# Float32 expert weights gathered with a cast in the gather, and half of the first FFN's shared units between its tiles

## What was changed

Both expert weight matrices come as one float32 input `w`, and the gather of the tiles reads it and casts to bfloat16 on the way. The bfloat16 copy, the 32 casts and the wait for them are gone. The first FFN keeps 64 units with its logits and 64 with its routing, and puts the other 128 between its tiles, ending 14 tiles ahead of the last; in both FFNs the units of a step now stand between M1 and M2.

```diff
-CASTS_AFTER = {5: 2, 7: 6, 9: 2, 11: 6, 13: 2, 15: 5}
...
-    casts = [("CAST", i) for i in range(32)]
...
-        if f == 0:
-            for u in rest:
-                unit(u)
-            rest = []
-        assert not casts
...
         n, done = len(rest), 0
+        steps = NTL - 14 if f == 0 else NTL
         for s in range(NTL):
             plan.append(("M1", f, s))
...
-            while done < n * (2 * s + 1) // (2 * NTL):
+            while done < min(n, n * (s + 1) // steps):
                 unit(rest[done])
                 done += 1
             plan.append(("M2", f, s))
             if s + NST < NTL:
                 plan.append(("WG", f, s + NST))
-            while done < n * (2 * s + 2) // (2 * NTL):
-                unit(rest[done])
-                done += 1
-            if f == 0 and s == NTL // 2:
+            if f == 0 and s == NTL - 11:
                 plan.append(("WK",))
                 plan.append(("WV",))
...
-    plan.extend(casts[:9])
-    del casts[:9]
...
-    w1_in = din("w1", (E * 128, NDK * H))
-    w2_in = din("w2", (E * 128, 2 * D))
+    w_in = din("w", (E * 128, NDK * H + 2 * D))
...
-                elif k == "CAST":
-                    r, h = (it[1] // 2) * 512, it[1] % 2
-                    e.dma_start(out=wbf[r:r + 512, h * 2048:h * 2048 + 2048],
-                                in_=(w2_in if h else w1_in)[r:r + 512, :]).then_inc(d_cast, 16)
...
-                        e.wait_ge(d_cast, 16 * 32)
...
-                    e.indirect_dma_start(out=ws[j % NST], out_offset=None, in_=wbf,
+                    e.indirect_dma_start(out=ws[j % NST], out_offset=None, in_=w_in,
```

More of the change, by code:

```diff
@@ L87, in unit @@
                 plan.append(("SW", gb))
-                for _ in range(CASTS_AFTER.get(gb, 0)):
-                    plan.append(casts.pop(0))
     def route(f):
@@ L221, in build_nc @@
     x_out = nc.dram_tensor("out", [S, D], F32, kind="ExternalOutput").ap()
-    wbf = nc.dram_tensor("wbf", [E * 128, NDK * H + 2 * D], BF16, kind="Internal").ap()
     u_dram = nc.dram_tensor("u_dram", [S, D], BF16, kind="Internal").ap()
@@ L310, in build_nc @@
     d_sw = [sem(f"d_sw{i}") for i in range(NSW)]
-    d_cast, d_u = sem("d_cast"), [sem(f"d_u{i}") for i in range(3)]
+    d_u = [sem(f"d_u{i}") for i in range(3)]
     d_xg = [sem(f"d_xg{i}") for i in range(3)]
@@ L1070 @@
         wr=rows(L0_ffn_router_w), rb=f32(L0_ffn_router_b).reshape(1, E),
-        w1=f32(f32(L0_ffn_w1).reshape(E, NDK, 128, H).transpose(0, 2, 1, 3).reshape(E * 128, NDK * H)),
-        w2=f32(f32(L0_ffn_w2).reshape(E, 2, 128, D).transpose(0, 2, 1, 3).reshape(E * 128, 2 * D)),
+        w=f32(np.concatenate([f32(L0_ffn_w1).reshape(E, NDK, 128, H).transpose(0, 2, 1, 3).reshape(E * 128, NDK * H),
+                              f32(L0_ffn_w2).reshape(E, 2, 128, D).transpose(0, 2, 1, 3).reshape(E * 128, 2 * D)], axis=1)),
         b1=f32(L0_ffn_b1),
```

## The program it belongs to

```python
x = x + 0.5 * ffn(layernorm(x))        # S=2048 tokens a core, D=1024
x = x + attention(layernorm(x))        # 64 landmarks
x = x + 0.5 * ffn(layernorm(x))        # the same weights again

def ffn(x):                            # E=64 experts, top 8, H=256
    probs = softmax(x @ router_w + router_b)
    tw, ti = top_k(probs, 8); tw = tw / sum(tw)
    routed = sum over the 8 experts e of a token: tw * (silu(x @ w1[e] + b1[e]) @ w2[e] + b2[e])
    shared = sum over 2 shared MLPs: silu(x @ sw1 + sb1) @ sw2 + sb2      # hidden 2048
    return routed + shared
```

## Baseline

| what | value |
|---|---|
| time, median of 3 runs | 3854.99 us (3770.82 to 3899.11) |
| profiled execution: time, span of the slowest core | 3755.67 us, 3754.1 us |
| from the start to 300 us (layer norm, logits, 64 units): DMA share, PE busy | 0.94, 146.23 us |
| 300 to 565 us (routing of the first FFN, 64 units): DMA share, PE busy | 0.89, 173.73 us |
| routing of the second FFN with 64 units, by the chain of waits | 2389.48 to 2582.09 us |
| HBM read, written | 858.40 MB, 284.16 MB |
| in the second FFN's tiles, one tile and one unit, by the chain | 4.67 us, of it 0.63 us ScalarE's silu |

### One profiled run, no edit

How to read it: one execution, slowest core, us unless ns; L and a number is a source line. 1 busy time by engine, 2 the same in 40 slices (tenths; PEclk the granted TensorE clock), 3 DMA queues, 4 the chain that set the end, 5 groups by cost and what they waited for, 6 DMA issues and landing times.

```text
span 3754.1 us, 52031 instructions; the slowest of 8 cores (3679.1 to 3754.1 us)
## 1 busy us (share of the span) xinstructions
PE 2342.0 (62%) x17734; PEld 1352.1 (36%) x17734; DVE 1385.0 (37%) x1952; ACT 978.4 (26%) x1685; POOL 1129.3 (30%) x1095
## 2 busy tenths in 40 slices
PE   1667669396666466661017975766888798799300
PEld 0333324144444344440012433323554455556100
DVE  2323521013222233335872244542333233233567
ACT  0221211013333333330011233222333343344100
POOL 1000000004444344446640000002444344344566
PEclk9878989699888888885558986888999999999655
DMA  9989969997788856668960111006778777666799
GB/s 185 114 97 121 98 94 113 123 126 253 258 278 264 252 191 212 206 224 268 283 204 1 23 34 54 4 0 162 260 245 245 231 236 208 196 224 217 252 314 316
DMA packets 209607, 674.57 MB, mean 180 GB/s; under 512 B 64939, under 2 KB 65515, under 8 KB 188240
## 3 DMA queue, kind: packets, MB, share of 16 engines
q0 software_dynamic: 144672, 445.13, 52.5%
q1 hardware_dynamic: 64688, 226.11, 16.2%
HBM read 858.40 MB, written 284.16 MB: 304 GB/s over the span
## 4 chain that ended last, share of the span: by engine, by line
PE 47%; DMA 26%; issue 11%; DVE 7%; ACT 5%; POOL 2%; another core or an unknown queue 1%; ACTq 0%; DVEq 0%; SPq 0%; POOLq 0%
PE p L478 43%; DMA arena<-wbf,widx 15%; DMA arena<-y_dram,sidx 5%; PE p L492 4%; DMA arena<-sw 3%; ACT arena L742 2%; DVE st L810 1%; DVE x_sb L974 1%; DMA u_dram<-arena 1%; POOL arena L453 1%; DMA sb_sb<-sb 1%; POOL arena L430 1%; DVE arena L941 1%; ACT uT L706 1%
## 5 line engine op out<-in xcount | busy, mean ns | idle before, releaser
L478 PE MATMUL p<-arena 128*128 128x128 bf16 (+5 forms) x10392 | 1382.9, 290 | 652.0 <-ACT arena L742 226.9
L478 PEld LDWEIGHTS p<-arena 128*128 128x128 bf16 (+2 forms) x10392 | 791.9, 103 | 1230.0 <-issue 853.1
L965 DVE COPY arena<-p 128x512 f32<-128x512 f32 x764 | 494.5, 685 | 1058.9 <-PE p L478 933.1
L492 PE MATMUL p<-cbf_sb,arena 128*128 128x128 bf16 x3440 | 303.7, 239 | 459.6 <-DVE arena L834 392.8
L430 POOL DMA_INDIRECT arena<-u_dram,tidx x382 | 382.4, 1001 | 679.1 <-PE p L492 617.6
L442 POOL DMA_INDIRECT arena<-wbf,widx x382 | 378.7, 991 | 489.9 <-PE p L478 187.8
L478 PE MATMUL p<-uT,arena 128*128 128x512 bf16 x2048 | 483.1, 390 | 21.4 <-DMA arena<-sw 18.3
L742 ACT ACTIVATE arena<-p,b1sel 128x128 bf16<-128x128 f32 x764 | 239.0, 364 | 926.4 <-PE p L478 875.7
L956 DVE SCALAR_TENSOR_TENSOR x_sb<-p,x_sb 128x512 f32<-128x512 f32 x256 | 176.3, 691 | 700.3 <-PE p L478 695.0
L492 PEld LDWEIGHTS p<-cbf_sb,arena 128*128 128x128 bf16 x3440 | 244.0, 108 | 475.3 <-issue 475.0
L734 ACT COPY arena<-p 128x1024 bf16<-128x1024 bf16 x382 | 386.7, 1012 | 81.1 <-PE p L492 72.5
(11 more groups left out here) (103 smaller groups left out, 699.2 us busy)
## 6 DMA issues: line engine op xcount, KB each, us to landing
y_dram<-arena SPq DMA_DIRECT2D x382, 512.0 KB
wbf<-w POOLq DMA_DIRECT2D x32, 2048.0 KB, 94.4
arena<-sw POOLq DMA_DIRECT2D x32, 1024.0 KB, 15.4
x_sb<-x SPq DMA_DIRECT2D x4, 2048.0 KB, 46.3
u_dram<-arena SPq DMA_DIRECT2D x32, 256.0 KB, 2.1
out<-x_sb SPq DMA_DIRECT2D x16, 512.0 KB, 8.3
arena<-u_dram,tidx POOLq DMA_INDIRECT x382
arena<-wbf,widx POOLq DMA_INDIRECT x382
```

The source lines that it names most:

```text
L478: return e.matmul(out=out, lhsT=lhsT, rhs=rhs, start=start, stop=stop, skip_group_check=True)
L492: ins = e.transpose(out=dst[:, dk * 128:dk * 128 + 128], in_=src[:, dk * n:dk * n + n], identity=idn)
L965: e.tensor_copy(out=yt[n % 3][:, dc * 512:dc * 512 + 512], in_=p01[:, dc * 512:dc * 512 + 512]).then_inc(dve_y, 1)
```

## Measured

The kernel now needs 2.6% more time.

The change made the kernel slower: 3890.34 us median of 4 runs (3874.96 to 4040.26) against 3826.81 us of 4 runs before (3770.82 to 3899.11). The ratio is 1.0265 with a 95% interval of 1.0189 to 1.0341, so the slowdown is clear of zero, while the interval reaches to either side of 2%. The profiled execution took 3874.96 us, its span 3873.4 us on core 3, which was the slowest core before as well (3754.1 us), so that the two traces can be set against each other core for core. Line 456 is now the matmuls, 420 the weight gathers, 431 the gathers of the combine, 720 the silu.

A forecast was written before the change was run, and what follows sets the result against it. DMA engines, mostly with casts, were taken to bound the kernel before the first FFN's tiles; 400 us gained there, some 210 given back in the loops, net about 190 below 3755; against the higher median 3620 us, between 3440 and 3820.

The forecast's parts named there:

- The first tile starts about 400 us earlier: Ahead of the first FFN's tiles: 286 us of units move away and the stretch before them shortens by 120 us.
- the shorter stretch ahead: The 565 us before the units: routing and layer norms, slowed by the casts, were to shorten by 120 us.
- That makes about 990 us a loop: Both tile loops: 745 us of tiles plus 240 us of waiting; first grows from about 854, second from 918.
- 745 us of tiles without waits: Each FFN's tile loop: 191 tiles at 3.9 us each.
- 240 us of waiting for weights: Each tile loop: some 40 of about 66 data-carrying gathers do not overlap another, each exposed for about 6 us.
- I take 14: Tile loops: a casting load of 1 MB takes 14 us, between half of 13.1 us and 18.4 us.
- The 8.4 us that stood for a gather from the copy: Tile loops before the change: the chain stops at weight gathers of some 8.4 us.
- At some 4 us more DMA time a gather, the engines' own work comes near the same: Tile loops: the DMA engines' own work comes to 950 to 1000 us, near the 990 us a loop.
- a tile falls from 4.67 us towards 3.9: Tile loops: the unit between M1 and M2 hides the silu, so two tiles hide some 8 us of a gather.
- The way to a slower kernel: Tile loops: gathers of 18 us or more saturate DMA, loops last 1200 us, about 3970 us total; slower given 0.13.

## Review

### Why the prediction was wrong

The main cause of the slowdown: the cast of the expert weights from float32 was done once, ahead of the tiles, and is now done in every gather of both FFNs, where the tile loops already stopped on the weight gathers. With the bfloat16 copy put back and the units left in their new place, the kernel took 3774 to 3787 us and its loops 926 and 924 us (medians of the cores); with the float32 gathers it takes 3875 us and more, and its loops 1121 and 1140. The casts' going brings the first weight gather forward by about 300 us (787 to 488); the two loops give back 195 and 216, some 110 us more than that. Of the 184 us by which the second loop of the slowest core is longer with float32 (941 to 1125), 142 us are weight gathers on the chain of waits (381 to 523 us): they are about as many, 36 and 35, and last 14.9 us on average where those from the copy last 10.6.

- **"The first tile starts about 400 us earlier": right in kind, a little large.** Core 3's first weight gather came 348 us earlier. Of that 270 us is the units between 565 and 835 us, and 78 us the shorter stretch ahead, which was put at 120. Both parts of the change were needed: with the units moved and the casts kept, the first gather still waited 250.6 us for the casts.
- **"That makes about 990 us a loop": wrong, and this is the step that failed.** The loops were forecast to cost 210 us together and cost 488 us on core 3 (875.6 to 1166.6 us and 928.3 to 1125.2 us). The sum had two terms, 745 us of tiles without waits and 240 us of waiting for weights, and both were too small.
  - The 3.9 us a tile behind the 745 was right where nothing waits (3.93 us measured). But with every weight gather after a buffer's first left out by index, so that no new weights arrive, the loops still took 824 and 841 us. They hold 34 and 26 us of token gathers at their start, and TensorE stands 53 and 42 us for weight gathers without data; those on the chain of the second loop were each issued right behind a load of the shared weights. The sum had put all of this at nothing.
  - With the data the loops are 342 and 284 us longer, where the sum had 240. TensorE's waits for weights come to 321 us in the first loop and 254 in the second, in 59 and 60 waits of 5.4 and 4.2 us. The sum had 40 waits of 6 us; nearly as many were found as gathers carry data, some 65. The matmuls were also busy 97 and 74 us longer than without the data, at a granted clock of 0.83 and 0.88 of the upper level, 2.4 GHz, instead of 0.94 and 0.96. How much of that cost the loops time stays open, since matmuls that run while a gather on the chain is under way cost nothing.
- **"I take 14" us for a casting gather: close.** The 35 weight gathers on the chain of the second loop average 14.9 us. The 8.4 us that stood for a gather from the copy was one of the shorter: 19 on the chain before average 11.1 us.
- **"At some 4 us more DMA time a gather, the engines' own work comes near the same": too large, and the engines' work alone was not the bound.** The 4 us was worked out from no row of the trace, and the runs show 2.6. With the busy shares named for the loops before, 0.73 and 0.78, it gives some 890 us for the first loop and 980 for the second, not 950 to 1000 for both. A gather carries 1.05 MB and costs 3.0 us of all 16 engines for each MB from the copy and 5.5 us from float32, which makes 2.6 us more a gather. The engines were 0.75 busy on average, so they did not bound the loops by their work alone. With each gather cut in two and its w1 half issued earlier, the median loops fell by 64 and 112 us at the same bytes, with a DMA share of up to 0.88. How much of the rest is wait and how much engine time stays open.
- **With the silu hidden, "a tile falls from 4.67 us towards 3.9": true of a tile, worth nothing for the loop.** In the second loop, with the copy kept and the units in their new place, the loop took 924 us against 929 (medians). The silu's 53 us left the chain and the weight gathers on it grew from 212 to 381 us; TensorE's waits for weights grew from 67 to 117 us, by about as much as the silu had taken. The tiles that a gather can hide behind became shorter, and the gather did not.
- **The way to a slower kernel came near in its outcome, and not by its mechanism.** The prediction named gathers of 18 us or more, saturated DMA engines and loops of 1200 us as the way to a slower kernel, and gave a slower one 13%. The loops came to 1166 and 1125 us on core 3 with gathers of 14.9 us and engines 0.75 busy: waiting was enough.
- **Not the main cause.** The units' new place: with float32 gathers and the units put back the loops were 1178 and 1135 us on cores 0 to 3, and these cores took 3978 to 4038 us, longer than the 3825 to 3873 us of the change. The masked gathers: 114 fewer of them in an FFN, with a like number of real ones, made the loops 38 and 24 us shorter. GpSimd's own time at a weight gather: 0.99 us on average before and after. TensorE's granted clock fell in the loops, from 0.87 to 0.83 and from 0.97 to 0.88 of the upper level, while the engine waited more; but with the units in their new place, the main line of matmuls holds 438 us of the second loop's chain at a clock of 0.94 with the copy and 449 us at 0.88 with float32, 11 of the 184 us between these loops.

### What to carry to other kernels

Before a conversion is moved out of a prologue into the transfers that use it, count how often the data are used and look at which wait the chain stops on there: here one cast served two FFNs, and both loops were already stopping on that gather. A unit of work that hides an engine's latency in a loop that stops on gathers also takes time from the gathers' cover: here the 53 us of silu came back as waiting for weights. Issuing half of each gather earlier did shorten the loops, by 64 and 112 us; a further buffer was not tried. When a loop is summed up as its work plus one wait, look for the waits that the sum puts at nothing: here the loops took 824 and 841 us without any new weights, where the sum had 745. The share of busy DMA engines, 0.75 here, did not tell that the loop was free to take more.

### What the runs showed of the hardware that was not expected

A masked row of an indirect gather costs little: leaving out 114 masked gathers of 128 rows in an FFN made a loop of about 1100 us 24 to 38 us shorter, with the gathers that carry data at other tiles. A masked gather can still be late: issued right behind a 1 MB load of the shared weights, one took 16.89 us on the chain. The profile's HBM read line counts masked gathers in full all the same: 1124.74 MB whether 130 MB of weights arrived or not, and 646.59 MB when they were not issued.

A gather that casts cost DMA time about in proportion to its float32 bytes: 5.5 us of the 16 engines for each MB of bfloat16 delivered, against 3.0 us from a bfloat16 source, 1.8 times as much for twice the bytes read.
